# The key bias as 128 equal rows from a DMA, and the fourth weights on ScalarE's queue

### What does this kernel compute?

```python
q = (hidden_states @ Wq + bq).reshape(b, s, NH, HD).transpose(0, 2, 1, 3)
k = (encoder_hidden_states @ Wk + bk).reshape(b, se, NKV, HD).transpose(0, 2, 1, 3)
v = (encoder_hidden_states @ Wv + bv).reshape(b, se, NKV, HD).transpose(0, 2, 1, 3)
q = _rmsnorm(q, qn_w)
k = _rmsnorm(k, kn_w)
scores = jnp.einsum('bhsd,bhed->bhse', q, k) * scale + attention_mask
probs = softmax(scores)
out = jnp.einsum('bhse,bhed->bhsd', probs, v).transpose(...).reshape(b, s, NH * HD) @ Wo
# H = 256, NH = 16, NKV = 4, HD = 128, s = 56, se = 1500, all float32
```

### Which lines change?

The bias is given as 128 equal rows in DRAM (256 KB in place of 2 KB) and loaded straight to where VectorE reads it. That load takes the fourth place of SyncE's queue; the fourth weight piece goes from there to the third place of ScalarE's queue; the identity (64 KB) goes from ScalarE's queue to SyncE's, behind `load_ctx(2)`. The bias product, ScalarE's copy of it and the two semaphores between them go. The products of ones behind the first key piece become two of 128 columns, and those behind the second become two of 64 columns in place of two of 128.

```diff
-        bk_row = at("bk_row", 0, [NKV * HD])
...
             load_kv(0)
             sp.dma_start(ctx_raw[:, 0, 1], a["ctxT"][:, 0, 1]).then_inc(ctx0_in[1], 16)
             load_kv(2)
-            load_kv(3)
+            sp.dma_start(bk[:, :], a["L0_bk"]).then_inc(bk_in, 16)
             load_ctx(1)
             load_ctx(2)
+            sp.dma_start(ident[:, :], a["ident"]).then_inc(id_in, 16)
             load_ctx(3)
             sp.dma_start(x[:, :], a["x"]).then_inc(x_in, 16)
...
             act.dma_start(ctx_raw[:, 0, 0], a["ctxT"][:, 0, 0]).then_inc(ctx0_in[0], 16)
             act.dma_start(w_raw[:, 1, 0:NKV * HD], a["w_kv"][P:2 * P, 0:NKV * HD]).then_inc(wk_in[1], 16)
-            act.dma_start(bk_row[:1, :], a["L0_bk"]).then_inc(bk_in, 16)
-            act.dma_start(ident[:, :], a["ident"]).then_inc(id_in, 16)
+            act.dma_start(w_raw[:, 1, NKV * HD:2 * NKV * HD], a["w_kv"][P:2 * P, NKV * HD:2 * NKV * HD]).then_inc(wk_in[3], 16)
             weights_high(0)
...
             weights_high(2)
-            act.wait_ge(bk_spread, 1)
-            act.copy(bk[:CH, :], ps[4][:CH, :]).then_inc(bk_ready, 1)
             weights_high(3)
...
-                    if kv == 0 and kc == 0:
-                        keep_clock(1, 7, ones[:, :])
-                        pe.wait_ge(bk_in, 16)
-                        pe.matmul(ps[4][:CH, :], ones[:1, :CH], bk_row[:1, :], start=True, stop=True).then_inc(bk_spread, 1)
-                    elif kv == 0:
-                        keep_clock(2, 7, ones[:, :])
+                    if kv == 0:
+                        keep_clock(2, 7, ones[:, 0:P >> kc])
...
             weights_low(2)
-            dve.wait_ge(bk_ready, 1)
+            dve.wait_ge(bk_in, 16)
             bias_keys(0)
...
-         ... "L0_bk": rows(i["L0_xattn_bk"], 1), ...
+         ... "L0_bk": rows(i["L0_xattn_bk"], P), ...
```

More of the change, by code:

```diff
@@ L323, in flamingo_program @@
         (dve_chain, pool_chain, act_chain, mhalf_set, ones_set, oT_set, var_ready, rstd_ready, xn_ready, xt_done,
-         xt_copied, w_hi, w_lo, wl_split, c_hi, c_lo, bk_spread, bk_ready, k_done, v_done, k_biased, v_copied, k_squared, k_summed, kr_ready, k_scaled,
+         xt_copied, w_hi, w_lo, wl_split, c_hi, c_lo, k_done, v_done, k_biased, v_copied, k_squared, k_summed, kr_ready, k_scaled,
          kt_done, kt_hi, kt_lo) = (sem(n) for n in (
             "dve_chain", "pool_chain", "act_chain", "mhalf_set", "ones_set", "oT_set", "var_ready", "rstd_ready",
-            "xn_ready", "xT_done", "xT_copied", "w_hi", "w_lo", "w1kv_lo_ready", "ctx_hi", "ctx_lo", "bk_spread", "bk_ready", "k_done", "v_done", "k_biased",
+            "xn_ready", "xT_done", "xT_copied", "w_hi", "w_lo", "w1kv_lo_ready", "ctx_hi", "ctx_lo", "k_done", "v_done", "k_biased",
             "v_copied", "k_squared", "k_summed", "k_r_ready", "k_scaled", "kT_done", "kT_hi", "kT_lo"))
@@ L1695, in shared_arrays @@
          "w_kv": np.concatenate([i["L0_xattn_Wk"], i["L0_xattn_Wv"], i["L1_xattn_Wk"].T, i["L1_xattn_Wv"].T], axis=1),
-         "L0_Wq": i["L0_xattn_Wq"], "L0_bk": rows(i["L0_xattn_bk"], 1), "L0_Wo": i["L0_xattn_Wo"],
+         "L0_Wq": i["L0_xattn_Wq"], "L0_bk": rows(i["L0_xattn_bk"], P), "L0_Wo": i["L0_xattn_Wo"],
          "L0_bq": np.repeat(i["L0_xattn_bq"].reshape(2, -1), TP, axis=0),
```

### Where does the old version spend its time?

The page is one execution under the profiler, slowest core; times in us unless marked ns, Lnnn a source line. Parts: engine busy times, 40 slices in busy tenths (PEclk is TensorE's granted clock), DMA queues, the critical chain, the costliest instruction groups (busy, mean ns, idle before and its releaser), DMA issues.

```text
span 175.4 us, 4032 instructions; the slowest of 8 cores (174.2 to 175.4 us)
## 1 busy us (share of the span) xinstructions
PE 170.5 (97%) x1637; PEld 137.1 (78%) x1637; DVE 127.3 (73%) x346; ACT 98.6 (56%) x157; POOL 45.3 (26%) x48
## 2 busy tenths in 40 slices
PE   7999999999999999999999999999999999999994
PEld 7788877487877799898999897899999863336993
DVE  0476887879999996978899556785699667699000
ACT  3384456358984699796974515832699704202220
POOL 0006996828970082000400020001230002600000
PEclk9999999999999999999999999999999999999999
DMA  5999999700000295796007999949700029996000
GB/s 151 201 276 318 318 328 282 172 10 2 0 4 0 43 233 206 157 282 220 4 0 159 229 296 289 277 164 188 161 4 4 4 84 312 269 287 221 0 4 13
DMA packets 14388, 27.06 MB, mean 154 GB/s; under 512 B 767, under 2 KB 11569, under 8 KB 13346
## 3 DMA queue, kind: packets, MB, share of 16 engines
q1 hardware_dynamic: 13866, 26.32, 53.7%
q10 hardware_dynamic: 504, 0.49, 1.2%
HBM read 26.75 MB, written 0.06 MB: 153 GB/s over the span
## 4 chain that ended last, share of the span: by engine, by line
PE 84%; DMA 5%; DVE 3%; ACT 3%; issue 2%; SPq 0%
PE psum L797 15%; PE psum L1230 6%; PE psum L918 6%; PE psum L847 6%; PE psum L997 5%; PE psum L1103 5%; PE psum L1013 5%; PE psum L1201 5%; DMA wo<-in_L_Wo 5%; PE psum L929 5%; PE psum L861 4%; PE psum L809 3%; PE psum L779 3%; PE psum L1117 2%; PE psum L1152 2%
## 5 line engine op out<-in xcount | busy, mean ns | idle before, releaser
L512 POOL TENSOR_TENSOR k_r<-k_var,minus_half 125x4 f32<-125x4 f32 x12 | 14.1, 1175 | 19.5 <-DVE k_var L1330 19.4
L797 PE MATMUL psum<-w_hi,ctx_hi 128*125 128x512 f32 x40 | 16.7, 418 | 0.0
L847 PE MATMUL psum<-kT_hi_lo,qT_hi 128*112 128x500 f32 x48 | 16.5, 401 | 0.2
L1374 DVE CUSTOM_DVE_ANT_0 probs<-psum,mask 112x500 f32<-112x500 f32 x24 | 15.7, 674 | 0.4 <-issue 0.4
L797 PE MATMUL psum<-w_lo,ctx_hi 128*125 128x512 f32 x40 | 15.8, 395 | 0.0
L797 PE MATMUL psum<-w_hi,ctx_lo 128*125 128x512 f32 x40 | 15.8, 394 | 0.0
L608 ACT ACTIVATE k_sq<-k_tok 125x512 f32<-125x512 f32 x12 | 7.6, 633 | 12.7 <-DVE k_tok L1311 12.7
L640 ACT ACTIVATE probs<-probs,s_neg_max 112x1500 f32<-112x1500 f32 x8 | 12.4, 1547 | 3.8 <-DVE s_neg_max L1379 3.8
L527 POOL TENSOR_SCALAR f_w_raw<-f_w_raw,w_scale 128x2048 f32<-128x2048 f32 x3 | 6.7, 2235 | 29.0 <-DVE w_scale L1304 29.0
L929 PE MATMUL psum<-ident,probs 112*125 112x112 f32 x96 | 13.4, 273 | 0.1
L515 POOL TENSOR_TENSOR k_tok<-k_tok,k_r 125x512 f32<-125x512 f32 x12 | 12.9, 1073 | 0.9
(11 more groups left out here) (284 smaller groups left out, 448.8 us busy)
## 6 DMA issues: line engine op xcount, KB each, us to landing
e_w<-in_e_w SPq DMA_DIRECT2D x7, 1024.0 KB, 10.0
e_w<-in_e_w SPq DMA_DIRECT2D x4, 768.0 KB, 13.6
wq<-in_L_Wq SPq DMA_DIRECT2D x1, 2048.0 KB, 15.5
wo<-in_L_Wo SPq DMA_DIRECT2D x4, 512.0 KB, 8.4
e_b<-in_e_b SPq DMA_DIRECT2D x2, 748.0 KB, 8.9
ctx_raw<-in_ctxT SPq DMA_DIRECT2D x5, 250.0 KB, 8.8
f_w_raw<-in_w_gateT SPq DMA_DIRECT2D x1, 1024.0 KB, 19.1
f_w_raw<-in_w_upT SPq DMA_DIRECT2D x1, 1024.0 KB, 23.6
```

Of the source, the lines that this page charges most:

```text
L512: pool.tensor_tensor(r, kvar[:, c % SLOTS, :], mhalf[:CH, 0:NKV], ALU.pow).then_inc(kr_ready, 1)
L797: mm = pe.matmul(ps[2 * kv + c % 2][:CH, :], t[:, c // PC, kc, c % PC * CH:(c % PC + 1) * CH], w[:, kc, kv * NKV * HD:(kv + 1) * NKV * HD] ...
L847: mm = pe.matmul(ps[m % 3][:TT, 0:SB], qq[:, 2 * u:2 * u + 2, :].rearrange("p h s -> p (h s)"), kT[:, u // 2, part, n * SB:(n + 1) * SB], ...
L1374: dve.tensor_tensor_reduce(out=probs[:TT, u % 4, n * SB:(n + 1) * SB], in0=ps[m % 3][:TT, 0:SB], in1=mask[:TT, n * SB:(n + 1) * SB], scale ...
```

### What were the times without the change?

| | before |
|---|---|
| time, median of 3 (lowest, highest) | 177.3 us (177.05, 177.43) |
| time of the profiled execution | 177.51 us |
| its span, slowest core (all cores) | 175.4 us (174.2 to 175.4) |
| TensorE busy | 170.5 us, 97% of the span |
| VectorE, ScalarE, GpSimd busy | 127.3, 98.6, 45.3 us |
| granted TensorE clock | 1.0 on all cores but one (0.998) |
| moved by DMA | 27.06 MB, mean 154 GB/s |

### What did the forecast say?

The prediction took TensorE to bound the kernel, with a chain of waits without a gap from 5.7 us on. Its sum was 177.3 - 0.8 + 0.3 = 176.8 us, range 176.1 to 177.7 us.

### What happened to the run time?

Change in run time: -0.24%.

The kernel after takes 176.91 us (median of 14 runs) beside 177.23 us for the kernel before (14 runs of the same comparison); the ratio is 0.9976, 95% interval 0.9967 to 0.9986. By that ratio the change makes the kernel faster by 0.42 us, give or take 0.17 us; the two medians lie 0.32 us apart.

The account below looks back on a forecast made before the run.

Parts of the forecast that it names:

- the removal: On TensorE's chain: taking out the bias product saves 1.05 us, and one more pair of ones puts back 0.22 us.
- the first stop: Start of the second key piece on TensorE: about 8.1 us in place of 8.9, 0.8 us saved.
- 0.3 us back: At the first scaled keys: TensorE wants them 0.8 us sooner, GpSimd has them only 0.1 us sooner; 0.5 us lasts.
- just holds: Low context part on VectorE: ends at 12.86 us, TensorE wants it at about 12.8 us, so no loss there.
- both terms: 0.8 us saved at the second key piece and 0.3 us lost again by the first scaled keys.
- a wait of 0.1 us: VectorE's string behind the third weights, which land at 8.9 us: it loses only a wait of about 0.1 us.
- The danger named: Fourth weights share DMA engines; third weights and bias land 0.7 us or more later: 177.8 us; slower by over 0.2%: 0.22.
- the other half of that danger: Loads: 254 KB more of bias rows cost about 0.8 us of DMA, ahead of loads that have slack.

### Why was the prediction right on the time, and where its account was off?

**The main cause.** The kernel became faster because the product that spread the key bias, 1.05 us, left TensorE's chain of waits. Before, that chain ran through TensorE without a gap from 5.7 us on (slowest core), and the second key piece could not start before the product. With the product and the old products of ones put back and all loads of the change kept, the kernel took 177.48 us beside 177.32 before, ratio 1.0012 (0.9998 to 1.0027): all of the gain is gone. With the change whole the ratio is 0.9976 (0.9967 to 0.9986). The forecast named the removal as the source, and that step holds. The removal needs the new order of the loads beside it, which the forecast did not see (below).

**How much comes at the first stop.** The forecast took 0.8 us there: 1.05 us less, 0.22 us more of ones. The profiled executions show 1.11 us on the mean over the cores (8.71 to 7.60 us). The second key piece now starts 0.76 us behind the start of the cast of its weights, which takes 0.62 us. With the cast where it was before, at 7.20 us, that would be 7.96 us and 0.75 us saved (an estimate from these numbers), which is the forecast's term. The other 0.36 us are a cast that started earlier, at 6.84 us. The change is not shown to cause that: in three other kernels without the product it started at 7.03 to 7.17 us and the second key piece at 7.74 to 7.84 us.

**How much is lost again, and where.** The forecast took 0.3 us back, all of it at the first scaled keys, as the end of VectorE's string of subtractions and bias additions behind the third weights; the low context part, it said, just holds. Measured, 0.53 us of the 1.11 us are gone by the first transposes, in three places: 0.26 us up to the value products, 0.13 us from there to the third chunk, 0.14 us from there to the transposes. Only the last is the one that the forecast charged.

The first and largest, 0.26 us, was not in the forecast at all. The chain of waits no longer runs through TensorE alone; it comes from the landing of the second key weights, their cast and their subtraction. Core 2 of the kernel after, its chain (start us, length us, what) and then one row of its timeline:

```profile
1.18 5.42 DMA w_raw<-in_w_kv
...
6.63 0.63 ACT w_hi L560
...
7.30 0.72 PE psum L858 x2
...
8.03 1.19 PE psum L858 x4
```

```profile
8.03 0.29 PEld L858 LDWEIGHTS psum<-w_lo,ctx_hi 128*125 128x125 f32 x2 [0.43 <-DVE w_lo L1278]
```

TensorE starts on the high part as soon as it is cast. A pair of products takes 0.47 us and VectorE's subtraction 0.69 us, so TensorE then waits for the low part. From the second key piece to the value products it takes 1.85 us on every core of the kernel before (1.87 at most) and 2.11 us on the mean after, about that or more on six cores of eight. The second, 0.13 us, is in part the same wait at the third weights, and in part the low context part: on five cores of eight the third chunk starts within 0.1 us of its end, where before it lay 0.7 us behind. So the step that failed was to take the first scaled keys for the only place where TensorE would have to wait.

A variant in which GpSimd took one subtraction of 0.69 us off VectorE's string gave 0.9981 (0.9963 to 0.9999), no better than the change itself, though the wait for the scaled keys was nearly gone (0.03 us left of 0.14). The trade had costs of its own: GpSimd took 1.30 us for that subtraction and on one core TensorE waited 0.50 us for it.

**Luck.** In the profiled executions both terms came out larger than forecast, the saving by 0.3 us and the loss by 0.2 us, and they offset each other. That 176.8 us lies so near to 176.91 us is in part owed to this; the ratio's interval leaves 0.25 to 0.58 us for the gain, of which 0.5 us was forecast.

**One core was read for all.** The forecast said that VectorE's string would lose only a wait of 0.1 us, from the slowest core of the profile, where the third weights were cast at 8.90 us. On the mean over the cores they were cast at 8.36 us, so their subtraction ended at 9.7 us and VectorE then waited some 0.5 us for TensorE's keys before it added the first bias at 10.24 us. That was slack that the change could use. Core 2 of the kernel before shows it:

```profile
9.05 0.69 DVE L1285 TENSOR_TENSOR w_lo<-w_raw,w_hi 128x512 fp32r<-128x512 f32 x1 [0.36 <-ACT w_hi L560]
9.49 0.62 ACT L560 CAST w_hi<-w_raw 128x512 fp32r<-128x512 f32 x1
10.26 0.69 DVE L1311 TENSOR_TENSOR k_tok<-psum,bk 125x512 f32<-125x512 f32 x1 [0.51 <-PE psum L861]
```

**The danger named was real, and slack took it up.** The way to the slower side was that the fourth weights on ScalarE's queue would hold back the third ones on SyncE's. They do: the cast of the third weights starts at 8.75 to 9.07 us on the mean in all five kernels with a load of 256 KB third on ScalarE's queue, and at 8.36 and 8.01 us in the two with the 2 KB row there. The Trainium skill, page "DMA: Bandwidth & Descriptors", section "Queues, rings and completion order", says that each DMA engine takes turns between the queues for which it has work, a packet at a time; the casts agree with that. In the kernel after it came to 0.4 us, and the 0.5 us of slack in VectorE's string took it up: the first bias addition moved from 10.24 to 10.02 us, earlier and not later. The forecast's price, 177.8 us for 0.7 us of delay, was too high: with the bias load left out the third weights were cast 0.7 us later than before (9.07 us), the first bias was added at 10.33 us, and the kernel still took 176.90 us beside 177.32. The same run prices the other half of that danger, the bias rows' own 256 KB, at nothing that can be measured: ratio 0.998 (0.9966 to 0.9995).

**What the forecast did not see.** It treated the fourth weights' new place only as a threat. The new order of the loads is a condition of the gain. With no product but the bias rows third on ScalarE's queue, the identity behind them and the fourth weights fourth on SyncE's, the kernel took 177.41 us beside 177.32, ratio 1.0012 (0.9993 to 1.003), though the second key piece started at 7.76 us on the mean. Over all executions its cores' spans were 174.73 us on the mean, where the kernel before had 174.67 and the kernel after 174.34 us. So neither part of the change gains anything alone: not the new order with the product (1.0012), and not the removal with the old places.

How the old places take the gain back is shown only in part. The fourth weights were cast at 10.31 us on the mean and not at 9.37 us, and VectorE's string from the first bias addition to the end of the low context part took 2.67 in place of 2.49 us. By an estimate from the waits on each core this put the third chunk 0.09 us and the first transposes 0.14 us later. The first transposes were 0.37 us later than in the kernel after (16.00, 15.63); the rest of that goes with second key weights and third weights that landed 0.2 us later in that execution. The variant without the bias load had its second key piece and third weights as late as this one; against it the old places cost 0.10 us at the first transposes and 0.32 us in the mean span over all executions (174.41, 174.73). What is left of the 0.32 us stays open, and so does the part of the identity, which moved too and was not tried by itself. The new order put into the kernel before gave 1.0002 (0.9989 to 1.0015), but there the fourth weights came late as well, at 10.29 us.

**Behind 16 us** everything followed TensorE, as forecast: 0.60 us at the queries, 0.51 us at the end of the profiled executions, 0.33 us in the mean span over all executions, 0.42 us (0.25 to 0.58) in the measured time of the slowest core. The granted clock was 0.998 to 1.0 on every core before and after, so the narrower products of ones behind the second key piece cost no clock.

### What carries over to other kernels?

Taking a small product out of a gapless TensorE chain saves nearly its length at that spot (0.75 to 1.1 us for 1.05 us here, with 0.22 us of ones put in), but afterwards TensorE meets the arrival of its operands, and less than half of the 1.05 us was left in the time. So add up what the next landing, cast and subtraction allow, on every core and not on the slowest alone. An idle time in brackets is not yet a loss: compare the spacing from start to start with that of a stretch without waits. When one load replaces another in a queue, ask which load comes to stand behind it: 256 KB of bias rows cost nothing that could be measured behind the third weights, and with the rows on ScalarE's queue and the fourth weights behind the third ones the whole gain was gone.

### What did the runs show of the hardware?

- One place further back, behind a load of only 2 KB, the fourth weights on ScalarE's queue were cast at 10.29 us on the mean in place of 9.37 us, while the third weights on the other queue were cast at 8.01 in place of 8.75 us. The later issue of that load (2.24 us in place of 1.66 us on core 2) is part of this; the rest was not tried.
- The landing of one and the same load differs between the cores of one execution by up to 1.3 us (cast of the third weights in the kernel after: 8.14 us on core 5, 9.41 us on core 7), more than the whole change is worth; means over eight cores moved by 0.2 to 0.3 us between kernels with the same loads ahead.
- One subtraction of 128x512 took 0.69 us on VectorE and 1.30 us on GpSimd. VectorE's subtraction of 128x500, which took 0.67 or 0.68 us on every core of the kernel after, took 1.04 us on the core where it ran beside GpSimd's for 0.50 us, and 0.68 us on the three cores where GpSimd's had ended before.
